# Rounds of two score pairs instead of three, with one unit of weighing and half a piece of the output stage in each

## The diff under test

A group now has 32 rounds of two score pairs. Rounds 0 and 1 carry one late unit each of the group before, rounds 2 and 3 none, all later ones one unit, and rounds 9 and 21 two. Every piece of the output stage is cut in two halves, and 22 rounds of a group carry a half: those from round 2 on whose number isn't 1 modulo 4, without round 31. The second turning and the first feed-forward product come one piece later in the list. ScalarE's exps are the same; its tanh stand two rounds after the round that completes their input.

```diff
-SIZES = [3] * 10 + [2] + [3] * 10 + [2]
-ENDS = [sum(SIZES[:r + 1]) for r in range(len(SIZES))]
-STARTS = [0] + ENDS[:-1]
-UNITS = [0, 0] + [2 - r % 2 for r in range(2, len(SIZES))]
-WEIGHED = [sum(UNITS[:r + 1]) for r in range(len(SIZES))]
-PLACE_ROUND = range(1, len(SIZES), 2)
+ROUND = 2
+ROUNDS = PAIRS // ROUND
+LATE = 2
+UNITS = [0] * 4 + [2 if r in (9, 21) else 1 for r in range(4, ROUNDS)]
+WEIGHED = [sum(UNITS[:r + 1]) for r in range(ROUNDS)]
+PLACE_ROUND = [r for r in range(2, ROUNDS) if r % 4 != 1][:22]
 SLOTS = len(PLACE_ROUND)
-TURN_ATT, PROJECT, TURN_Z2, UP, DOWN = 0, 2, 9, 11, 28
+TURN_ATT, PROJECT, TURN_Z2, UP, DOWN = 0, 2, 10, 12, 28
...
-                    group, place = divmod(UP + DC * f + DC - 1, SLOTS)
-                    over, r = divmod(PLACE_ROUND[place] + 1, len(SIZES))
-                    tanh_after[group + over, ENDS[r] - 1] = f
+                    group, place = divmod(2 * (UP + DC * f + DC - 1) + 1, SLOTS)
+                    tanh_after[group, ROUND * (PLACE_ROUND[place] + 2) - 1] = f
...
+                def project(t, k, to):
+                    last = by_columns(to, att_feat[:, k, t * P:(t + 1) * P], wp[:, k, :], k == 0, k == DC - 1)
                     if k == DC - 1:
+                        last.then_inc(proj_mm, 1)
...
+                def up(f, k, half, bank):
+                    cols = slice(half * D, (half + 1) * D)
+                    last = by_columns(bank[:, cols], w1[:, k, f * P:(f + 1) * P], ffn_in[:, k, cols], k == 0, k == DC - 1)
+                    if k == DC - 1 and half == 1:
                         last.then_inc(up_mm, 1)
...
-                            for unit in range(WEIGHED[-1], 2 * STEPS):
-                                weigh(gg - 1, unit)
-                        if r == 1 and gg > 0:
-                            turn_sums(gg - 1)
+                        if r < LATE and gg > 0:
+                            weigh(gg - 1, WEIGHED[-1] + r)
                         for unit in range(WEIGHED[r] - UNITS[r], WEIGHED[r]):
                             weigh(gg, unit)
                         if r in PLACE_ROUND and c > 0:
-                            out_piece(c - 1, group * SLOTS + r // 2)
+                            out_half(c - 1, group * SLOTS + PLACE_ROUND.index(r))
+                        if r == LATE and gg > 0:
+                            turn_sums(gg - 1)
```

More of the change, by code:

```diff
@@ L797, in by_columns, with turn @@
                     return last
-                def turn(bank, source):
-                    for t in range(GT):
+                def turn(bank, source, tiles=range(GT)):
+                    for t in tiles:
                         for q in range(4):
@@ L808, in turn_sums, with turn_att, turn_z2 @@
                     turn(ps_sums, lambda t: sums_sb[:, t * P:(t + 1) * P]).then_inc(sums_turned, 1)
[L810 to L822, removed]
-                    if k == DC - 1:
+                def turn_att(k, bank, tiles=range(GT)):
+                    last = turn(bank, lambda t: att[:, t, k * P:(k + 1) * P], tiles)
+                    if GT - 1 in tiles:
+                        last.then_inc(att_turned, 1)
+                def project(t, k, to):
+                    last = by_columns(to, att_feat[:, k, t * P:(t + 1) * P], wp[:, k, :], k == 0, k == DC - 1)
+                    if k == DC - 1:
+                        last.then_inc(proj_mm, 1)
+                def turn_z2(k, bank, tiles):
+                    last = turn(bank, lambda t: z2[:, t, k * P:(k + 1) * P], tiles)
+                    if GT - 1 in tiles:
+                        last.then_inc(z2_turned, 1)
+                def up(f, k, half, bank):
+                    cols = slice(half * D, (half + 1) * D)
+                    last = by_columns(bank[:, cols], w1[:, k, f * P:(f + 1) * P], ffn_in[:, k, cols], k == 0, k == DC - 1)
+                    if k == DC - 1 and half == 1:
                         last.then_inc(up_mm, 1)
@@ L829, in down, with out_half @@
                         last.then_inc(down_mm, 1)
-                def out_piece(o, s):
+                def out_half(o, h):
+                    s, half = divmod(h, 2)
                     if TURN_ATT <= s < TURN_ATT + DC:
                         k = s - TURN_ATT
-                        if k == 0:
+                        if h == 0:
                             wait(pe, y_ready, 2 * o)
                             pe.wait_ge(group_done, Q_GROUPS * o + 2)
-                        else:
+                        elif half == 0:
@@ L838, in out_piece @@
                             pe.wait_ge(af_ready, 2 * o + 1)
                             pe.wait_ge(group_done, Q_GROUPS * o + 4)
-                        turn_att(o, k, ps_out)
+                        turn_att(k, ps_out, range(2 * half, 2 * half + 2))
                     elif PROJECT <= s < PROJECT + GT:
                         t = s - PROJECT
-                        if t == 0:
+                        if half == 0 and t == 0:
                             pe.wait_ge(w_step, 4)
                             pe.wait_ge(af_ready, 2 * o + 2)
-                        elif t == 2:
+                        elif half == 0 and t == 2:
@@ L847, in out_piece @@
                             pe.wait_ge(x1_ready, 2 * o + 1)
-                        project(t, ps_out[:, (t % 2) * D:(t % 2 + 1) * D])
+                        project(t, half, ps_out[:, (t % 2) * D:(t % 2 + 1) * D])
                     elif TURN_Z2 <= s < TURN_Z2 + DC:
                         k = s - TURN_Z2
-                        pe.wait_ge(z2_ready, o + 1) if k == 0 else pe.wait_ge(fi_ready, 2 * o + 1)
-                        turn_z2(k, ps_out)
+                        if half == 0:
+                            pe.wait_ge(z2_ready, o + 1) if k == 0 else pe.wait_ge(fi_ready, 2 * o + 1)
@@ L853, in out_piece @@
+                        turn_z2(k, ps_out, range(2 * half, 2 * half + 2))
                     elif UP <= s < UP + DC * FT:
-                        f, k = divmod(s - UP, DC)
-                        if s == UP:
+                        f, step = divmod(h - 2 * UP, 2 * DC)
+                        if h == 2 * UP:
                             pe.wait_ge(w_step, 6 + FT)
                             pe.wait_ge(fi_ready, 2 * o + 2)
-                        elif k == 0:
+                        elif step == 0:
@@ L859, in out_piece @@
                             pe.wait_ge(half_ready, FT * o + f)
-                        up(f, k, ps_out)
+                        up(f, step % DC, step // DC, ps_out)
                     elif DOWN <= s < DOWN + GT * FT // 2:
-                        t, pair = divmod(s - DOWN, FT // 2)
-                        if s == DOWN:
+                        t, f = divmod(h - 2 * DOWN, FT)
+                        if h == 2 * DOWN:
                             pe.wait_ge(half_ready, FT * o + FT)
                         if t == 0:
-                            pe.wait_ge(hidden_ready, FT * o + 2 * pair + 2)
-                        elif t == 2 and pair == 0:
+                            pe.wait_ge(hidden_ready, FT * o + f + 1)
+                        elif t == 2 and f == 0:
@@ L868, in out_piece @@
                             pe.wait_ge(y_ready, 2 * o + 1)
-                        for f in (2 * pair, 2 * pair + 1):
-                            down(t, f, ps_out[:, (t % 2) * D:(t % 2 + 1) * D])
+                        down(t, f, ps_out[:, (t % 2) * D:(t % 2 + 1) * D])
                 for gg in range(GROUPS):
                     c, group = divmod(gg, Q_GROUPS)
-                    for r in range(len(SIZES)):
-                        for p in range(STARTS[r], ENDS[r]):
+                    for r in range(ROUNDS):
+                        for p in range(ROUND * r, ROUND * r + ROUND):
@@ L876, in _ @@
                             scores(gg, p)
-                        if r == 0 and gg > 0:
-                            for unit in range(WEIGHED[-1], 2 * STEPS):
-                                weigh(gg - 1, unit)
-                        if r == 1 and gg > 0:
-                            turn_sums(gg - 1)
+                        if r < LATE and gg > 0:
+                            weigh(gg - 1, WEIGHED[-1] + r)
                         for unit in range(WEIGHED[r] - UNITS[r], WEIGHED[r]):
@@ L892, in _ @@
                 for k in range(DC):
-                    turn_att(o, k, ps_scores[:, k, :])
+                    turn_att(k, ps_scores[:, k, :])
                 for t in range(GT):
@@ L896, in _ @@
                         pe.wait_ge(af_ready, 2 * o + 2)
-                    project(t, [ps_scores[:, 2, :], ps_out][t // 2][:, (t % 2) * D:(t % 2 + 1) * D])
+                    for k in range(DC):
+                        project(t, k, [ps_scores[:, 2, :], ps_out][t // 2][:, (t % 2) * D:(t % 2 + 1) * D])
                 for half in range(2):
@@ L1067, in _ @@
                     if c > 0:
-                        for s in range(group * SLOTS, (group + 1) * SLOTS):
-                            after_piece(c - 1, s)
```

(4 more changed lines are left out.)

## What the kernel has to compute

```python
# x: 4096 tokens x 256; 16 heads of 16; F = 1024; all float32
h = layernorm(x) * (1 + ca) + sa
q = einsum('bnhd,hed->bnhe', heads(h), Wq)        # queries, keys and values are the same q
attn = softmax(einsum('bnhe,bmhe->bhnm', q, q) * sqrt(16), axis=-1)
y = einsum('bhnm,bmhe->bnhe', attn, q).reshape(B, N, D) @ Wp.T + bp
x = x + ga * y
h = layernorm(x) * (1 + cb) + sb
z = silu((layernorm(h) * gamma + beta) @ w1 + b1) @ w2 + b2   # w1, w2 dequantised
x = x + gb * (h + 0.5 * z)
```

## The kernel as it stood

| | before |
|---|---|
| median of three runs | 2074.18 us |
| profiled execution | 2074.52 us, its span 2072.7 us |
| PE (TensorE matmul) busy | 1958.2 us, 94% |
| ACT (ScalarE) busy | 1966.9 us, 95% |
| DVE (VectorE) busy | 377.8 us, 18% |
| granted TensorE clock | 0.993 |
| ScalarE idle before an exp, waiting for scores | 18.6 us, 36 times |

### Its profile

The page is one execution under the profiler, slowest core; times in us unless marked ns, Lnnn a source line. Parts: engine busy times, 40 slices in busy tenths (PEclk is TensorE's granted clock), DMA queues, the critical chain, the costliest instruction groups (busy, mean ns, idle before and its releaser), DMA issues.

```text
span 2072.7 us, 42098 instructions
## 1 busy us (share of the span) xinstructions
PE 1958.2 (94%) x18325; PEld 533.5 (26%) x18325; DVE 377.8 (18%) x903; ACT 1966.9 (95%) x2174; POOL 70.4 (3%) x35
## 2 busy tenths in 40 slices
PE   5888889999999999999999999999999999999997
PEld 4311112222222222222222222222222222222224
DVE  7310002210031100410022100311004100231004
ACT  3899999999999999999999999999999999999982
POOL 0000000100010000100001000100001000010000
PEclk9999999999999999999999999999999999999998
DMA  5541111211111221111211111111111112111100
GB/s 160 150 124 46 35 50 41 51 51 42 55 38 48 51 50 51 46 45 41 56 46 50 51 43 53 37 49 51 51 51 45 46 41 56 46 41 41 31 12 12
DMA packets 121337, 108.05 MB, mean 52 GB/s; under 512 B 21936, under 2 KB 120112, under 8 KB 120896
## 3 DMA queue, kind: packets, MB, share of 16 engines
q1 hardware_dynamic: 120400, 103.69, 18.8%
q10 hardware_dynamic: 752, 1.67, 0.2%
HBM read 96.49 MB, written 8.65 MB: 51 GB/s over the span
## 4 chain that ended last, share of the span: by engine, by line
ACT 46%; PE 42%; issue 7%; DVE 1%; ACTq 0%; DVEq 0%
ACT attend_probs L744 45%; PE attend_sums L788 21%; PE attend_scores L776 13%; PE attend_out L796 6%; PE attend_scores L796 1%; PE attend_out L802 1%; PE attend_sums L802 1%; ACT attend_half_tanh L729 1%; ACT attend_ffn_in L753 0%; PE attend_scores L802 0%; DVE attend_st L1085 0%; DVE z L1097 0%; DVE attend_rsqrt_work L91 0%; DVE attend_rsqrt_work L93 0%; DVE attend_rs L95 0%
## 5 line engine op out<-in xcount | busy, mean ns | idle before, releaser
L744 ACT ACTIVATE attend_probs<-attend_scores 128x1024 f32<-128x1024 f32 x2048 | 1891.6, 1038 | 18.6 <-PE attend_scores L776 18.6
L788 PE MATMUL attend_sums<-attend_probs,values 128*17 128x512 f32 x8192 | 1011.2, 597 | 0.0
L776 PE MATMUL attend_scores<-asks,keys 64*128 64x512 f16 x4096 | 673.3, 384 | 74.1 <-ACT attend_probs L744 57.4
L776 PEld LDWEIGHTS attend_scores<-asks,keys 64*128 64x128 f16 x4096 | 150.9, 94 | 886.0 <-ACT attend_probs L744 817.2
L788 PEld LDWEIGHTS attend_sums<-attend_probs,values 128*17 128x17 f32 x8192 | 171.3, 96 | 392.4 <-issue 337.3
L796 PE MATMUL attend_out<-w,hidden 128*32 128x256 f32 x1920 | 124.2, 379 | 0.0
L796 PE MATMUL attend_out<-attend_ffn_in,w 128*32 128x512 f32 x896 | 116.6, 592 | 0.0
L927 DVE COPY attend_sums_sb<-attend_sums 128x512 f32<-128x512 f32 x32 | 22.2, 692 | 487.4 <-PE attend_sums L788 487.4
L991 DVE TENSOR_SCALAR attend_half_in<-attend_out,b_col 128x512 f32<-128x512 f32 x56 | 42.0, 751 | 333.4 <-PE attend_out L796 332.4
L796 PEld LDWEIGHTS attend_out<-w,hidden 128*32 128x32 f32 x1920 | 62.0, 110 | 86.3 <-issue 64.2
L1001 DVE TENSOR_TENSOR base<-attend_out,base 128x512 f32<-128x512 f32 x14 | 9.7, 691 | 376.6 <-PE attend_out L796 376.6
(11 more groups left out here) (140 smaller groups left out, 548.2 us busy)
## 6 DMA issues: line engine op xcount, KB each, us to landing
keys<-parts_dram SPq DMA_DIRECT2D x768, 64.0 KB
keys<-parts_dram SPq DMA_DIRECT2D x256, 56.0 KB
asks<-parts_dram SPq DMA_DIRECT2D x192, 64.0 KB
start_x_in<-L_attn_x SPq DMA_DIRECT2D x8, 512.0 KB, 9.5
parts_dram<-start_q_parts SPq DMA_DIRECT2D x16, 256.0 KB, 2.5
attend_x_now<-L_attn_x SPq DMA_DIRECT2D x8, 512.0 KB, 4.3
out<-base SPq DMA_DIRECT2D x16, 256.0 KB, 2.7
asks<-parts_dram SPq DMA_DIRECT2D x64, 56.0 KB
```

The costliest lines, as they stand in the source:

```text
L744: act.activation(probs[n % P_RING], ps_scores[:, 2 * slot:2 * slot + 2, :], ACT.Exp, scale=scale)\
L776: last = pe.matmul(ps_scores[:, 2 * (n % S_RING) + b, :], keys[rows, part % K_RING, hq, col:col + P], asks[rows, group * Q_HEADS + hq, :], ...
L788: last = pe.matmul(ps_sums[32 * hq:32 * hq + E1, :], values[:, j + STEPS * b, (gg % Q_GROUPS) * Q_HEADS + hq, :], probs[n % P_RING][:, b, ...
```

## Measured

New time over old: 1.0084, so slower.

The changed kernel takes 2091.35 us (2090.27 to 2091.74, four runs) against 2073.84 us for the kernel before on the same chip: a ratio of 1.0084, 95% interval [1.0066, 1.0101]. It is slower by some 17 us, and lies above the forecast range of 2062 to 2087 us.

What follows compares the result with a forecast made beforehand. ScalarE was taken to set the pace, TensorE almost as full. Seven chunks times 3.1 us of new idle, 22 us, against 20 us lost now meant no clear change: 2075 us, range 2062 to 2087.

Steps and rivals of the forecast that it cites:

- the slack of the score ring: Between TensorE's scores and ScalarE's exps: estimated at 0.43 us, the work that no longer stands between two scores.
- average out at 1.84 us: TensorE's rounds: three full rounds and an empty one, 7.37 us, just match ScalarE's 7.35 us; two exps take 1.84 us.
- 3.1 us per chunk: ScalarE's loss per chunk: about 1.5 us with full rounds, 0.6 us in the first group, 1.0 us in groups with tanh.
- The lengths of TensorE's rounds: New rounds on TensorE: 1.95 us with half a piece, 1.52 us without, 2.38 us for rounds 9 and 21.
- The pile-up of the double rounds: Rounds 9 and 21 on TensorE: their extra 0.54 us isn't recovered; TensorE falls some 1.9 us behind by round 24.
- The price of a switch from scores to weighing: On TensorE, 32 per group for 22: counted inside the 0.98 us of a weighing unit; 0.04 us less per round gives 2058 us.
- ScalarE's pace: Main stage: ScalarE sets the pace at about 0.92 us per exp, with TensorE almost as full.
- The limit that the prediction named for the best case: ScalarE's gaps after short rounds: closing them all wins 20 us, near 2055 us, as no exp or tanh goes away.
- The rival: Score/weighing switches on TensorE: ten more per group make it late by their sum; no chance of its own, slower had 0.35.

## Review

### Why the prediction was wrong

**The main cause.** The change made the kernel 17 us slower because its schedule weighs too close behind the exps, with other work queued behind the weighing. Here a light round is one without half a piece of the output stage, and a full round one with it. From round 22 of a group on, each even round starts a unit whose last probabilities come from the pair scored just before that round, while the ring of scores lets TensorE arrive one exp earlier. After a light round TensorE has caught up; it then stands about 0.37 us, the half piece waits behind it, and the next scores come late to ScalarE. The kernel before had 0.0 us of idle time before the weighing, the changed one 46.2 us in 125 waits. With only the half piece and the weighing swapped in four rounds of a group the kernel took 2078.3 us instead of 2091.35 us, with the same work, rounds and switches. A chunk took 242.68 us instead of 244.59 us, and all of the difference stands in its four stretches from round 21 of a group to round 9 of the next (152.45 against 150.55 us). With the weighing moved close behind the exps already from round 14 on, the waits were 80.9 us and it took 2112.21 us. With the weighing moved one unit back from round 14 on, the waits were 0.2 us and it took 2075.22 us, but this kernel also has a round without weighing and so one switch less per group.

**Not every wait cost time.** The swapped kernel still had 32.3 us of waits of the weighing, and in those stretches it was as fast as the kernel with 0.2 us (150.55 us per chunk both). Some 10 of the 46.2 us stand in the first chunk, where a group took 58.7 us in the changed kernel and in the kernels without the waits alike. What cost time were the waits with half a piece behind them: the swap left 14 us less of waits and gained 13 us.

**The step that failed.** The prediction took the slack of the score ring, 0.43 us, as the only link between the two engines, and let a light round and full ones average out at 1.84 us. It never asked when the probabilities of a unit are ready, so this wait stood in its sum at nothing. The runs put it at 1.90 us per chunk, 13 us over seven chunks, of a miss of 16 us. The rest, about 3 us, lies in sizes: the sum had the changed kernel 3.1 us per chunk above ScalarE's own pace, and with the wait removed it is 3.6 to 3.9 us. That the kernel with the weighing one unit back takes 2075.22 us, next to the forecast of 2075 us, is in part luck, as its round without weighing gives it some 2 us.

**What held.** The lengths of TensorE's rounds: 1.95 us with half a piece, 1.52 us without, as read afterwards in the trace of the changed kernel. The pile-up of the double rounds: with the weighing one unit back and only one double round the kernel took 2066.07 us, 9 us below the kernel with two. The price of a switch from scores to weighing is part of these lengths. The Trainium skill, TensorEngine Tiling (Array Packing), Key Properties, says that a change of tiling mode drains TensorE. The trace agrees in direction: the first unit after two score pairs takes 0.98 us, the one right after it 0.86 us (a double unit is 1.84 us), so about 0.12 us for that switch.

**ScalarE's pace held too.** The prediction read 0.92 us per exp and called ScalarE the engine that sets the pace. In the first chunk, where there is no output stage, an exp takes 0.917 us in the changed kernel and in its four variants. In the kernel before, a round of three pairs took 2.75 us, three times that. TensorE was the one that waited. The third score pair of a round starts when the exp of three pairs earlier is done. Two windows of the trace before show that exp, which ends at 1001.42 + 1.04 = 1002.46 us, and the weight load of the third pair that it releases at 1002.51 us:

```profile
1001.42 1.04 ACT L744 ACTIVATE attend_probs<-attend_scores 128x1024 f32<-128x1024 f32 x1
```

```profile
1002.51 0.10 PEld L776 LDWEIGHTS attend_scores<-asks,keys 64*128 64x128 f16 x2 [0.47 <-ACT attend_probs L744]
```

The third pair starts 0.36 us behind the second, the second 0.23 us behind the first: TensorE waits 0.13 us in such a round. The chain of waits from 960 to 1025 us lists these short waits as TensorE's scores, and so gives TensorE 92% of the time, which hides them. The limit that the prediction named for the best case holds as well. As an estimate, 256 exps at 0.917 us and eight tanh, each of which moves the end of the next exp by 0.51 us, are 238.8 us. The chunk before took 242.00 us, so at ScalarE's pace at most 3.2 us per chunk could be won, 22 us over seven, which is some 2052 us for the 2055 us that it named. The best kernel measured, with 240.93 us per chunk, is 2.1 us above that.

**The rival.** That ten more switches per group make the kernel slower is not what happened: the kernel with all of them and one double round took 2066.07 us, under the 2074.31 us of the kernel before. What the switches cost by themselves was only read from rows, not tried alone.

### What to carry to other kernels

In a fixed interleaving of two engines, write down for each step not only its length but which result of the other engine it needs and how many results behind that one runs. A consumer that needs the producer's newest result but one can't use the slack that light steps earn, and the slack is lost without a gap that is easy to see. Putting independent work of the same round ahead of it was worth 13 us here, and moving it one unit back 16 us, of which some 2 us came from a round that this emptied. A wait cost time here only where other work was queued behind it: 32.3 us of such waits stayed and cost nothing that could be measured. And an engine's pace is to be read from the ends of its instructions in a stretch where nothing else binds, neither from their starts nor from their mean length.

### What the runs showed of the hardware that was not expected

- The exps of 128x1024 end 0.917 us apart when nothing holds ScalarE, but they start only 0.904 us apart, so each record is 13 ns longer than the one before it, until a start has to wait. Two exps of the first chunk, 45 apart, in the kernel with the weighing one unit back and one double round:

```profile
219.80 1.02 ACT L743 ACTIVATE attend_probs<-attend_scores 128x1024 f32<-128x1024 f32 x1
```

```profile
260.47 1.60 ACT L743 ACTIVATE attend_probs<-attend_scores 128x1024 f32<-128x1024 f32 x1
```

  The starts are 40.67 us apart, 0.904 us each, and the ends 41.25 us, 0.917 us each. So a long record is a sign that ScalarE is ahead, not that it is late: the mean exp is 1167 ns in the fastest kernel (2066.07 us) and 1094 ns in the slowest (2112.21 us). The 0.904 us can't be used to work out what is left to win.
- An exp whose scores came late has the shortest record, 1.02 us, as its wait stands before it. The Trainium skill, Perfetto Trace Analysis, Per-instruction lifecycle, says that phases like the semaphore wait fall outside the reported window, and the trace agrees. The wait still shows little as idle time: only what exceeds the 0.1 us by which a record of 1.02 us overlaps the next one. So the changed kernel lost 17 us with 2 us less of idle time, and its busy time rose by 19.3 us for the same work.
- The start-to-start distance of the same exp in consecutive chunks, 242.00 and 244.58 us, told the loss at once; the idle column didn't.
